# Value product of an attention kernel as three rounded products of high and low parts, one slot later in the step

### Which function is being tuned?

```python
q_c = hidden_size @ Wq_c.T + bq_c
q = (q_c @ Wq_up.T + bq_up).reshape(b, s, NH, Q_HEAD).transpose(0, 2, 1, 3)
kv = hidden_size @ Wkv_c.T + bkv_c
kv_nope, kv_rope = (kv[..., :KV_LORA], kv[..., KV_LORA:])
kvu = (kv_nope @ Wkv_up.T + bkv_up).reshape(b, s, NH, QK_NOPE + V_HEAD).transpose(0, 2, 1, 3)
k_nope, v = (kvu[..., :QK_NOPE], kvu[..., QK_NOPE:])
k_rope = jnp.broadcast_to(kv_rope[:, None, :, :], (b, NH, s, QK_ROPE))
k = jnp.concatenate([k_nope, k_rope], axis=-1)
scores = jnp.einsum('bhqd,bhkd->bhqk', q, k) / np.sqrt(Q_HEAD)
attn = jax.nn.softmax(scores, axis=-1)
o = jnp.einsum('bhqk,bhkv->bhqv', attn, v)
out = jnp.einsum('bhsv,Hv->bsH', o, Wo) + bo      # Wo is (H, V_HEAD)
```

### What was edited?

The float32 product of `wv_now` and `ctx` becomes three float32r products of their high and low parts. ScalarE rounds `ctx` to `ctx_hi` (slot 1, behind its exponential) and the weights to `wv_hi` (slot 4 of the step before); VectorE subtracts to get `wv_lo` (slot 0, behind `normalise`) and `ctx_lo` (slot 2, behind the row maximum). VectorE's `chunk_max` and `chunk_guard` stand under slot 2 instead of slot 1, behind `context_lo`. TensorE's product moves from slot 2 to slot 3, still behind the transposes; `add_output` stays in slot 3. The last two steps' products behind the loop keep the old form. The helpers used are these:

```diff
@@ -139,6 +139,9 @@
         ("eps2", [P, 1], F32), ("fence2", [P, 1], F32), ("root2", [P, 2], F32),
     ])
     put(weights_at, [
+        ("ctx_hi", [P, S], F32R), ("ctx_lo", [P, S], F32R), ("wv_hi", [P, VD], F32R), ("wv_lo", [P, VD], F32R),
+    ])
+    put(weights_at, [
         ("w1_hi", [P, HT, FP], F32R), ("w1_lo", [P, HT, FP], F32R),
         ("w2_hi", [P, HT, FP], F32R), ("w2_lo", [P, HT, FP], F32R),
         ("w3_hi", [P, FT, H], F32R), ("w3_lo", [P, FT, H], F32R),
@@ -212,6 +215,7 @@
             sem(n) for n in ("score_psum", "max_done", "exp_done", "rcp_done"))
         inv_stored, inv_loaded = ([sem(f"{n}{u}") for u in range(2)] for n in ("inv_stored", "inv_loaded"))
         probt_psum, probt_done = sem("probt_psum"), sem("probt_done")
+        wv_hi_done, wv_split, ctx_hi_done, ctx_split = (sem(n) for n in ("wv_hi_done", "wv_split", "ctx_hi_done", "ctx_split"))
         ctx_psum, ctx_done, o_psum, o_added = sem("ctx_psum"), sem("ctx_done"), sem("o_psum"), sem("o_added")
 
         dq_loaded, dq3_loaded = sem("dq_loaded"), sem("dq3_loaded")
@@ -513,6 +517,13 @@
                 if j == TB - 1:
                     last.then_inc(ctx_psum, 1)
 
+            def values_split(n):
+
+                pe.wait_ge(wv_split, n + 1)
+                pe.wait_ge(ctx_split, n + 1)
+                three(bank(7), (m["wv_hi"][:, :], m["wv_lo"][:, :]),
+                      (m["ctx_hi"][:, :], m["ctx_lo"][:, :])).then_inc(o_psum, 1)
+
             def values(n, u, o):
 
                 pe.wait_ge(ctx_done, n + 1)
@@ -563,8 +574,8 @@
                             attend(n - 1, 1 - u, j)
                     if tau == 0:
                         queries(n, 1, u)
-                    if tau == 2 and not (isinstance(n, int) and n < 2):
-                        values(n - 2, u, bank(7))
+                    if tau == 3 and not (isinstance(n, int) and n < 2):
+                        values_split(n - 2)
                     if tau == 3 and not last:
                         queries(n + 1, 0, 1 - u)
                     if last and 3 <= tau < 3 + TB:
@@ -789,6 +800,16 @@
                 act.activation(m["prob_t"][:, u, s, :, t * P:(t + 1) * P],
                                bank(4 + tau % 2).rearrange("p (j q) -> p j q", j=TB), ACT.Copy).then_inc(probt_done, 1)
 
+            def value_weights_hi(n, u):
+
+                act.wait_ge(wv_loaded[u], 8 * (n - u) + 16)
+                after(act, o_psum, n)
+                split_hi(m["wv_hi"][:, :], m["wv_now"][:, u, :]).then_inc(wv_hi_done, 1)
+
+            def context_hi(n, u):
+                act.wait_ge(ctx_done, n + 1)
+                split_hi(m["ctx_hi"][:, :], m["ctx"][:, u, :]).then_inc(ctx_hi_done, 1)
+
             def sum_of_heads(b):
                 after(act, y_psum, TB * b)
                 act.activation(m["o_now"][:, :], m["osum"][:, bass.ds(b * S, S)], ACT.Identity,
@@ -809,11 +830,15 @@
                                    accum_out=m["rowsum"][:, u, tau:tau + 1]).then_inc(exp_done, 1)
                     if tau == 0:
                         queries_hi(2 * n + 1, 1, u)
+                    if tau == 1 and not (isinstance(n, int) and n < 2):
+                        context_hi(n - 2, u)
                     if tau == 2 and last:
                         act.wait_ge(bvs_done, 1)
                         sum_of_heads(0)
                     if tau == 4 and not last:
                         queries_hi(2 * n + 2, 0, 1 - u)
+                    if tau == 4 and not first and not last:
+                        value_weights_hi(n - 1, 1 - u)
 
             step(0, 0, first=True)
             step(1, 1)
@@ -1124,6 +1149,15 @@
                                   bank(7).rearrange("p (t q) -> p t q", t=TB),
                                   m["inv_sum"][:, u, :].rearrange("p (q t) -> p t q", t=TB), ALU.mult).then_inc(ctx_done, 1)
 
+            def value_weights_lo(n, u):
+
+                dve.wait_ge(wv_hi_done, n + 1)
+                split_lo(m["wv_lo"][:, :], m["wv_now"][:, u, :], m["wv_hi"][:, :]).then_inc(wv_split, 1)
+
+            def context_lo(n, u):
+                dve.wait_ge(ctx_hi_done, n + 1)
+                split_lo(m["ctx_lo"][:, :], m["ctx"][:, u, :], m["ctx_hi"][:, :]).then_inc(ctx_split, 1)
+
             def add_output(n, product):
 
                 dve.wait_ge(o_psum, n + 1)
@@ -1222,8 +1256,12 @@
                             invert(n - 1, 1 - u)
                         if not early:
                             normalise(n - 2, u)
+                            value_weights_lo(n - 2, u)
                     if tau == 1:
                         queries_lo(2 * n + 1, 1, u)
+                    if tau == 2:
+                        if not early:
+                            context_lo(n - 2, u)
                         chunk_max(c, u)
                         chunk_guard(c, u)
                     if tau == 3:
```

### What did one profiled run look like?

One profiled execution on the slowest core, in us unless ns is written; L12 is line 12 of the kernel. 1 busy time (PEld: TensorE's weight loads), 2 busy tenths in 40 slices (PEclk: granted clock), 3 DMA queues, 4 the chain that ended last, 5 costly groups with the idle time before them and its releaser, 6 DMA issues.

```text
span 1533.9 us, 29371 instructions
## 1 busy us (share of the span) xinstructions
PE 1496.0 (98%) x7572; PEld 1090.2 (71%) x7572; DVE 1186.9 (77%) x3014; ACT 859.3 (56%) x1950; POOL 450.1 (29%) x580
## 2 busy tenths in 40 slices
PE   6989999999999999999999999999979999999997
PEld 5867676676766767667676676766558888878886
DVE  6779998998989989899898998989877643444413
ACT  4567677676776767767677676676642432222211
POOL 0024344443444434444344443444410000000000
PEclk9999999999999999999999999999989999999999
DMA  8832323223232232322323223223332210010000
GB/s 276 276 93 74 91 65 90 73 72 91 65 84 79 68 95 65 83 80 67 96 65 84 79 66 97 65 81 82 97 100 75 81 50 6 0 55 0 28 1 28
DMA packets 109937, 119.78 MB, mean 78 GB/s; under 512 B 36944, under 2 KB 79824, under 8 KB 109904
## 3 DMA queue, kind: packets, MB, share of 16 engines
q1 hardware_dynamic: 109616, 118.58, 27.5%
q10 hardware_dynamic: 288, 0.79, 0.2%
HBM read 97.30 MB, written 21.95 MB: 78 GB/s over the span
## 4 chain that ended last, share of the span: by engine, by line
PE 93%; DVE 3%; DMA 1%; ACT 1%; SPq 1%; issue 0%; DVEq 0%; ACTq 0%
PE banks L408 17%; PE banks L410 16%; PE banks L409 16%; PE banks L511 14%; PE banks L497 14%; PE banks L520 3%; PE banks L486 2%; PE banks L489 2%; PE banks L488 2%; PE banks L490 2%; PE banks L487 2%; DMA x_all<-x_dram 1%; PE banks L542 1%; PE banks L532 1%; PE banks L429 1%; DMA m_rows<-m_st 1%
## 5 line engine op out<-in xcount | busy, mean ns | idle before, releaser
L789 ACT ACTIVATE prob_t<-banks 128x512 f32<-128x512 f32 x512 | 305.7, 598 | 244.4 <-PE banks L497 244.2
L1219 DVE TENSOR_REDUCE negmax<-banks 128x1 f32<-128x512 f32 x512 | 348.8, 686 | 72.2 <-PE banks L410 66.5
L808 ACT ACTIVATE prob<-banks,negmax 128x512 f32<-128x512 f32 x512 | 353.0, 690 | 80.2 <-DVE negmax L1219 34.9
L907 POOL TENSOR_TENSOR w_neg<-below,w_neg 128x256 f32<-128x256 f32 x384 | 316.1, 823 | 129.1 <-DVE w_pos L1010 96.9
L497 PE MATMUL banks<-ident,prob 128*128 128x128 f32 x2048 | 306.8, 272 | 2.7 <-ACT prob_t L789 2.7
L497 PEld LDWEIGHTS banks<-ident,prob 128*128 128x128 f32 x2048 | 255.2, 140 | 70.0 <-ACT prob L808 3.0
L408 PE MATMUL banks<-kv_lo,qe_hi 128*128 (+1 forms) x512 | 256.5, 501 | 1.1 <-DVE qe_lo L962 1.1
L511 PE MATMUL banks<-prob_t,c_now 128*64 128x512 f32 x1024 | 233.8, 598 | 0.0
L410 PE MATMUL banks<-kv_hi,qe_hi 128*128 (+1 forms) x512 | 201.0, 393 | 0.0
L409 PE MATMUL banks<-kv_hi,qe_lo 128*128 (+1 forms) x512 | 200.8, 392 | 0.0
L907 POOL TENSOR_TENSOR w_neg<-below,minus 128x256 f32<-128x256 f32 x64 | 47.5, 742 | 509.7 <-DVE above L1000 509.7
(11 more groups left out here) (133 smaller groups left out, 2189.2 us busy)
## 6 DMA issues: line engine op xcount, KB each, us to landing
m_now<-m_rows SPq DMA_DIRECT2D x64, 512.0 KB, 3.4
inv_sum<-inv_row SPq DMA_DIRECT2D x128, 128.0 KB, 3.1
m_rows<-m_st SPq DMA_DIRECT2D x16, 512.0 KB, 3.7
w_in<-w_ffn_dram SPq DMA_DIRECT2D x64, 128.0 KB, 2.8
c_now<-c_rows SPq DMA_DIRECT2D x64, 128.0 KB, 4.0
dq<-w_out SPq DMA_DIRECT2D x64, 128.0 KB, 2.6
dq_in<-dq SPq DMA_DIRECT2D x22, 256.0 KB, 2.8
wn_in<-wq_nope_dram SPq DMA_DIRECT2D x16, 256.0 KB, 3.7
```

What stands on the lines that cost most here:

```text
L789: act.activation(m["prob_t"][:, u, s, :, t * P:(t + 1) * P], bank(4 + tau % 2).rearrange("p (j q) -> p j q", j=TB), ACT.Copy).then_inc(pro ...
L808: act.activation(m["prob"][:, tau, :], bank(tau % 4), ACT.Exp, bias=m["negmax"][:, tau:tau + 1], accum_out=m["rowsum"][:, u, tau:tau + 1]) ...
L907: pool.tensor_tensor(m["w_neg"][:, :], m["below"][:, i, :], m["minus1"][:, :] if i == 0 else m["w_neg"][:, :], ALU.add).then_inc(pool_step, 1)
L1219: dve.tensor_reduce(m["negmax"][:, tau:tau + 1], bank(tau % 4), AX_X, ALU.max, negate=True).then_inc(max_done, 1)
```

### What were the times without the change?

| measure | before |
| --- | --- |
| median time, us | 1535.52 (1533.27 to 1536.5) |
| profiled execution, its own time, us | 1535.7 |
| its span, us | 1533.9 |
| mean granted TensorE clock | 0.993 |
| TensorE matmuls busy | 1496.0 us, 98% |
| VectorE busy | 1186.9 us, 77% |
| ScalarE busy | 859.3 us, 56% |
| GpSimd busy | 450.1 us, 29% |
| chain that ended last | 93% TensorE, 3% VectorE |

### What happened to the run time?

The kernel now needs 4.9% more time.

The changed kernel takes 1610.3 us (median; 1609.72 to 1613.7) beside 1534.39 us of the kernel before in the same comparison: 75.9 us more, a ratio of 1.049 (95% interval 1.0473 to 1.0507). The profiled execution's span goes from 1533.9 to 1608.1 us, with TensorE's mean granted clock at 0.991 beside 0.993.

The account below looks back on a forecast made before the run. The prediction took one loop of TensorE and VectorE, through the wait for `ctx_lo`, to bound the kernel. It made each step 1.0 us longer, +64 us in 62 steps: 1598 us, range 1570 to 1616.

Parts of the forecast that it names:

- TensorE's own work: On TensorE alone, three float32r products replace the old 0.85 us product: some 0.16 us less a step, 10 us in 62 steps.
- When `ctx_lo` comes: ScalarE's `ctx_hi`, then VectorE's `ctx_lo` end about 712.35; TensorE, through slot 3's transposes at about 711.3, stands for 1 us.
- The loop: VectorE works without a pause from slot 4's row maximum to the next `ctx_lo`; with TensorE one loop, 1.0 us longer.
- The rival: VectorE and ScalarE run ahead, 0.82 us more fits VectorE's pauses, TensorE alone sets the step: about 1526 us; faster 0.07.
- the loop's lengthening: Slot 4's row maximum starts at about 715.25 instead of 714.21, after 0.1 wake, 0.75 for products and 2.05 to that maximum.
- The length of a step before: An attention step of the kernel before takes 15.9 us, with TensorE never idle.

### Why was the prediction right, and where its sum was short?

The prediction was 1598 us, a slowdown of 64 us by a new wait of TensorE for `ctx_lo`; 76 us were measured (1610.3 beside 1534.39), inside the range of 1570 to 1616 and near its upper end.

The main cause of the outcome: TensorE stands in slot 3 of each of 62 steps until VectorE has written `ctx_lo`, 1.12 us a step on the mean, and everything that VectorE does next hangs on the matmuls behind that wait. With the old product in the new slot and every added split still made, the kernel took 1538.07 us, a ratio of 1.0006 (0.9991 to 1.0022); with only the wait for `ctx_lo` put in front of that same product it took 1620.05. With the three products behind the five matmuls of the next queries instead of ahead of them it took 1546.63.

Point by point:

- **TensorE's own work.** The step said that the three products cost 0.16 us less than the old one, and so gain 10 us. Right: behind the same wait, the old product gives 1620.05 us and the three products 1610.3, which is 9.75 us more, and the mean step is 17.38 us beside 17.21. The gain is real but can't be seen in the total, where the wait outweighs it. The old product cost TensorE 0.85 us before, and a float32r product costs 0.23. The Trainium skill, page "FP8 and Floating Point Precision", section "TensorE Precision Notes", gives true float32 4 passes through the array; taking the 0.23 us for one pass, an estimate from that count is 0.92, and the trace's 0.85 is near it.
- **When `ctx_lo` comes.** The step followed ScalarE (exponential of slot 1, readout of its sum, rounding to `ctx_hi`) and then VectorE's subtraction, and had TensorE stand for about 1 us. The trace after shows just that order, and VectorE does wait 0.19 us for `ctx_hi`. The sizes were near: `ctx_hi` 0.62 us, estimated at 0.65; `ctx_lo` 0.69, as read. TensorE stood for 1.12 on the mean. Meanwhile the matmuls of the queries, which need nothing of `ctx_lo`, stood behind the product that does: they start at 705.49, right behind the three products that start at 704.72. The Trainium skill, page "PSUM — Partial Sum Buffer", section "Engine vs sequencer instructions", says that "ScalarE/VectorE/GpSimdE queues are strict FIFO", and of TensorE that a weight load can overlap running matmuls while matmuls start and complete in program order. This trace agrees on both sides: the queries are the case on TensorE, and VectorE, which stood for `ctx_hi`, took its reading of the next weights (`w_max`, 704.49), which needs nothing of it, only behind `ctx_lo` at 703.88.
- **The loop.** The step said that from slot 4's maximum VectorE works without a pause up to the next `ctx_lo`, so that nothing wins the wait back. One added subtraction of 0.61 us ahead of `ctx_lo` lengthened the step by 0.61 us, and the same subtraction behind `ctx_lo` by nothing (1608.76 us in all). That pair shows that length ahead of `ctx_lo` counts in full and that the place behind it is free. VectorE's pause ahead of slot 4's maximum stays at 0.91 us in the changed kernel, so inside the loop its added work does lengthen the step, though without the wait it did not. That the rest of the round, from slot 4's maximum on, lies in the loop is read from the timeline; no run lengthened it there.
- **The rival** said that VectorE's 0.82 us of added work fits into its pauses and that TensorE alone then sets the step, 1526 us. Its first half is right, as the 1538.07 us with all that work and the old product, but without the wait, show. Its second half could not come about here, since work that fits an engine's pauses can still end too late for the one that waits. And even without the wait 1526 was out of reach: VectorE's pause of 0.93 us is used up by 0.82 of work and 0.19 of waiting for `ctx_hi`, so its own round is about as long as the step of 16.00 us was, and a faster TensorE can't shorten it. In the run of 1538.07 us VectorE's pause ahead of slot 4's maximum had all but gone and the step was 16.02; with the products behind the queries it had gone too, and the kernel took 1546.63.
- **What was mis-sized: the loop's lengthening, forecast at 1.04 us, measured at 1.21.** Two terms. The chain inside the loop was 0.09 us too short: TensorE's first product starts 0.15 us after `ctx_lo` ends, where the sum had put 0.1 that no row gave, and 0.04 were spread over the rest, so that the shorter of the two kinds of step is 17.13 us where 16.00 + 1.04 was forecast; that is 0.09 x 62 = 6 us. And a term was missing: every second step is 17.30 us, 0.17 longer, since VectorE's first maximum in it starts 0.11 us after the end of the instruction ahead of it, where otherwise it starts 0.08 us before that end; 0.17 x 31 = 5 us. Two steps make one turn of the program's loop, and this is the place where it turns. Before, VectorE made the 0.17 us up within the step: in the other kind of step its maxima of slots 2 and 3 take 1.46 us together, as the second one stands for slot 3's scores, whose last matmul ends at 711.88, and in this kind only 1.29. So the pause ahead of slot 4's maximum was 0.93 and 0.92 us, and every step had 16.00; once VectorE's round set the step, nothing made it up. The two make 11 of the 12 us that the sum was short.
- **The length of a step before** was said to be 15.9 us; the trace shows 16.00. The sum did not use it.

The kernel before, VectorE, in the other kind of step and then around the turn of the loop:

```profile
711.15 1.46 DVE L1219 TENSOR_REDUCE negmax<-banks 128x1 f32<-128x512 f32 x2
...
722.85 0.88 DVE L1010 TENSOR_TENSOR w_pos<-w_pos,above 128x256 f32<-128x256 f32 x2
723.84 0.69 DVE L1219 TENSOR_REDUCE negmax<-banks 128x1 f32<-128x512 f32 x1
...
727.32 1.29 DVE L1219 TENSOR_REDUCE negmax<-banks 128x1 f32<-128x512 f32 x2
...
730.21 0.69 DVE L1219 TENSOR_REDUCE negmax<-banks 128x1 f32<-128x512 f32 x1 [0.92 <-PE banks L410]
```

The additions end at 723.73 and the maximum starts at 723.84; in the other step of the pair it starts 0.08 us before their end. That the loop's turn itself causes this is read from its place alone; no run tried the kernel without the loop.

### What carries over to other kernels?

When a change replaces an operand by one that two other engines must prepare, add up when that operand is ready against when the consumer's in-order queue reaches it, before counting anybody's busy time: here the preparation without the wait cost nothing that could be measured (a ratio of 1.0006), and with it the kernel lost 76 us. Put such a product behind work of its own engine that does not need it; five matmuls (1.16 us) put ahead of it brought back 64 us, and the rest of the wait, about 0.19 us a step, stayed. To find out whether an engine's added work sits in a loop, put a dummy of known length once ahead of and once behind the instruction that signals: the two times tell on which side of it length counts.

### What did the runs show of the hardware that was not expected?

With one more VectorE subtraction of 128x512 in each step, directly ahead of the one that writes `ctx_lo`, the kernel took 1659.4 us, 49 us more than the change (1610.3), and the length of its usual steps explains 38. In the profiled execution six single steps out of 62 took 18.7 to 19.2 us instead of 17.7. The table by stretches has TensorE's granted clock there (us; busy us and count of TensorE, its weight loads, VectorE, ScalarE and GpSimd; granted clock; DMA share; GB/s):

```profile
896.00:900.00 4.00, 4.00 (x25) 3.35 (x23) 3.83 (x9) 3.58 (x9) 2.73 (x4) 1.00 0.00 0
900.00:904.00 4.00, 3.03 (x20) 2.35 (x18) 3.81 (x8) 3.88 (x10) 2.36 (x3) 1.00 0.21 34
904.00:908.00 4.00, 3.15 (x9) 2.56 (x10) 2.60 (x7) 1.80 (x5) 0.62 (x1) 0.72 0.36 112
908.00:912.00 4.00, 4.00 (x19) 1.96 (x19) 2.61 (x10) 2.04 (x5) 0.00 (x0) 0.86 0.62 167
```

The granted clock falls from 1.00 (2.4 GHz) to a mean of 0.72 and 0.86 in two stretches of 4 us, a mix of the 2.4 and 1.2 GHz levels, right after a stretch in which TensorE stood for about 1 of 4 us. There the matmuls of the queries start 0.43 us apart instead of 0.23. In this kernel TensorE pauses 1.65 and 1.81 us in turn ahead of the product; all six falls come shortly after a pause of 1.81, but most such pauses have no fall behind them, and no run shows what told the six apart. In the changed kernel, with pauses of about 1.05 and 1.2 us, the clock of each 100 us from 300 to 1100 shows 1.00. The Trainium skill, page "TensorE: Matmul & The Clock Gate", section "What's actually happening", says that the default state is throttled and that activity releases the throttle. The traces agree with it in so far as, among the attention steps from 300 to 1100 us of all seven kernels the clock fell only in the one with the longest pauses. The six long steps cost 7 us together. The profiled execution took 1651.94 us at a mean clock of 0.988; the others of this kernel, 1657.4 to 1663.61 us, had 0.98 to 0.983, so more of the same is the likely rest of the 11 us; those executions were not traced.
